# Two rows of a gated recurrent layer per core: row 0's rank product by token halves, row 1 normalised on ScalarE, decay product on two row tiles, row 1's output turned by token halves in place, last output in finer parts

### What is the reference?

```
xn = layernorm(x)                                  # x: 16 x 512 tokens x 256
delta = shifted(xn) - xn
xp  = tanh((xn + delta * mu0) @ W_x0.T)            # 5 groups of 32
mu_r, mu_w, mu_k, mu_v, mu_g = xp (per group) @ W_x2 + x_bias
r, k, v, g = (xn + delta * mu_*) @ W_*.T
w  = -exp(tanh((xn + delta * mu_w) @ W_w1.T) @ W_w2.T + b_w2)
o_t = r_t (S + bonus k_t v_t);  S = exp(w_t) S + k_t v_t      # 4 heads, 32 x 64 states
s  = (groupnorm(o) * gn_w + gn_b) * silu(g) @ W_o.T
h  = gelu(xn @ (alpha1 sign(W1)) + b1);  z = h @ (alpha2 sign(W2)) + b2   # alpha: mean |w|
out = x + s * silu(z)
```

### What does the change do?

- Row 0: `rank` is split into `rank_half` for each half of the tokens and `rank_w`; VectorE makes `delta` and `y0` half by half, ahead of row 1's statistics. `x_high` of row 0 moves behind both tanh steps on ScalarE.
- Row 1: the normalised input comes from ScalarE (`Identity` with scale `rstd` and bias `-mean*rstd`) and no longer from VectorE. `mix0`, `rank_w` and `rank` of row 1 come earlier, ahead of `alpha_in` on VectorE and of the first `ffn1` on TensorE.
- `w_proj`: two products over 64 rows each, into two banks outside `proj_ps`, in place of two over 128 rows with a zero-padded weight (`ww2_z` and `place_ww2` go).
- Output: `o_transpose`, `o_affine` and `o_gate` work on token halves and not on channel halves; row 1's goes through `back_ps` and so doesn't wait for row 0's output. Row 1's last half is made in two quarters, with three stores for the row. `keep_warm` (4 products) goes, and one of 14 `warm_up`.
- Loads: `rk` goes ahead of `w1_cols`, `w2_cols` ahead of `w1_rows`, row 1's second half ahead of `rank`, `heads` ahead of `end`; `mix` is split.
- The order of steps changes on every engine. In the front `k_proj`, `w_proj` and `r_proj` of row 0 come right behind `mus`; behind `attend` of row 1 now stand `g_proj` 0 and `ffn2` 6 too, which stood ahead of it.

```diff
@@ loads, SyncE
             do(load_x, ROW1, 0)
+            do(load_x, ROW1, 1)
             do(load_group, ROW0, "rank")
-            do(load_x, ROW1, 1)
             do(load_group, ROW0, "w")
+            do(load_group, ROW0, "rk")
             do(load_group, ROW0, "w1_cols")
-            do(load_group, ROW0, "rk")
+            do(load_group, ROW0, "w2_cols")
             do(load_group, ROW0, "w1_rows")
-            do(load_group, ROW0, "w2_cols")
...
@@ ScalarE
+            def ln_apply(n, p, h):
+                act.wait_ge(shift_ln_ready, h + 1)
+                for c in range(h * HC, (h + 1) * HC):
+                    last = act.activation(xn[:, p, c, :], xt[:, p, c, :], ACT.Identity,
+                                          bias=shift_ln[:, c:c + 1], scale=rstd[:, p, c:c + 1])
+                last.then_inc(xn_ready[p], 1)
...
-            def o_affine(n, p, a):
+            def o_affine(n, p, h):
                 once(act, gn_ready, n)
-                act.wait_ge(oT_psum[a], n)
-                act.activation(front_ps[:, a * BANK:(a + 1) * BANK], front_ps[:, a * BANK:(a + 1) * BANK], ACT.Identity,
-                               bias=gnb_s[:, a:a + 1], scale=gnw_s[:, a:a + 1]).then_inc(oT_ready[a], 1)
+                act.wait_ge(oT_psum[h], n)
+                for a in range(HB):
+                    own = by_block(o_bank(p, h))[:, a, :]
+                    last = act.activation(own, own, ACT.Identity, bias=gnb_s[:, a:a + 1], scale=gnw_s[:, a:a + 1])
+                last.then_inc(oT_ready[h], 1)
...
@@ VectorE
+            def ln_shift(n, p, h):
+                c = slice(h * HC, (h + 1) * HC)
+                dve.wait_ge(ln_rstd, 2 * p + h + 1)
+                dve.scalar_tensor_tensor(shift_ln[:, c], meanvar[:, p, c, 0], -1.0, rstd[:, p, c], ALU.mult, ALU.mult)\
+                    .then_inc(shift_ln_ready, 1)
+            def mix0_half(n, p, h):
+                landed_once(dve, "mu", n)
+                dve.wait_ge(delta_ready, h + 1)
+                lo, hi = h * HT, (h + 1) * HT
+                for a in range(HB):
+                    last = dve.scalar_tensor_tensor(y0[:, a, lo:hi], delta[:, p, a, lo:hi], mu0_s[:, a:a + 1],
+                                                    xnT[:, p, a, lo + 1:hi + 1], ALU.mult, ALU.add)
+                last.then_inc(y0_ready, 1)
...
-            def o_gate(n, p, a):
-                dve.wait_ge(oT_ready[a], n)
-                taken(dve, f"g{a}", p)
-                for m in range(HB):
-                    wait(dve, s_psum[m], p)
-                dve.tensor_tensor(og[:, a, :], front_ps[:, a * BANK:(a + 1) * BANK], sg[:, p, a, :], ALU.mult).then_inc(og_ready[a], 1)
+            def o_gate(n, p, h):
+                dve.wait_ge(oT_ready[h], n)
+                for a in range(HB):
+                    taken(dve, f"g{a}", p)
+                wait(dve, s_psum[h], p)
+                half = slice(h * HT, (h + 1) * HT)
+                dve.tensor_tensor(og[:, :, half], by_block(o_bank(p, h)), sg[:, p, :, half], ALU.mult).then_inc(og_ready[h], 1)
...
             do(ln_apply, ROW0, 1)
+            do(shift, ROW0, 0)
+            do(mix0_half, ROW0, 0)
+            do(shift, ROW0, 1)
+            do(mix0_half, ROW0, 1)
             do(ln_stats_step, ROW1, 0)
-            do(shift, ROW0, 0)
-            do(shift, ROW0, 1)
-            do(mix0, ROW0)
             do(ln_stats_step, ROW1, 1)
-            do(x_low, ROW0)
-            do(ln_apply, ROW1, 0)
-            do(ln_apply, ROW1, 1)
+            do(ln_shift, ROW1, 0)
+            do(ln_shift, ROW1, 1)
             do(mix_w, ROW0)
+            do(even_rows, ROW0)
             do(mix, ROW0, 0)
             do(mix, ROW0, 1)
+            do(mix, ROW0, 2)
             do(shift, ROW1, 0)
-            do(mix, ROW0, 2)
-            do(alpha_in, ROW0)
+            do(x_low, ROW0)
             do(shift, ROW1, 1)
             do(mix0, ROW1)
-            do(even_rows, ROW0)
             do(mix, ROW0, 3)
+            do(alpha_in, ROW0)
...
@@ TensorE
+            def rank_half(n, p, h):
+                landed_once(pe, "rank", n)
+                pe.wait_ge(y0_ready, h + 1)
+                lo, hi = h * HT, (h + 1) * HT
+                mm(front_ps[:, T + lo:T + hi], [(wx0_s[:, a, 2 * R:], y0[:, a, lo:hi]) for a in range(HB)])\
+                    .then_inc(xp_psum, 1)
...
             def w_proj(n, p):
-                once(pe, ww2_ready, n)
-                free_proj("w2", p)
-                for b in range(2):
-                    last = mm(proj_ps[:, b * HT:(b + 1) * HT], [(ww2_z[:, b, :], wt[:, p, :])])
-                last.then_inc(proj_psum, 1)
+                taken(pe, "w1", p)
+                if p == 0:
+                    pe.wait_ge(xh_ready, 2)
+                    pe.wait_ge(xnT_ready, 2)
+                    pe.wait_ge(xl_ready, 1)
+                else:
+                    pe.wait_ge(yt_ready, STEPS + W2_AFTER)
+                for j in range(2):
+                    half = slice(j * GLR, (j + 1) * GLR)
+                    last = mm(w2_banks(p)[:, j, :], [(ww2_f[half, :], wt[half, p, :])])
+                last.then_inc(w2_psum, 1)
...
             def o_proj(n, p, b):
                 landed_once(pe, "end", n)
-                for a in range(HB):
-                    pe.wait_ge(og_ready[a], n)
-                for c in range(b * HC, (b + 1) * HC):
-                    last = mm(front_ps[:, c * HID:(c + 1) * HID],
+                pe.wait_ge(og_ready[half_of(b)], n)
+                if b < 2:
+                    wait(pe, sgt_ready[b], p)
+                else:
+                    pe.wait_ge(gelu_done, MT * B)
+                for k, c in enumerate(range(*PARTS[p][b])):
+                    last = mm(s_bank(p, b)[:, k, :],
                               [(og[:, a, c * P:(c + 1) * P], wo_s[:, a, :]) for a in range(HB)])
                 last.then_inc(s_psum[b], 1)
...
@@ TensorE's order, front
             do(w_rank, ROW0)
-            do(w_proj, ROW0)
             do(mus, ROW0, 3)
-            do(ffn1, ROW0, 0)
             do(k_proj, ROW0)
-            do(rank, ROW1)
+            do(w_proj, ROW0)
+            do(r_proj, ROW0)
+            do(rank_w, ROW1)
+            do(rank, ROW1)
+            do(ffn1, ROW0, 0)
+            do(alpha_out, ROW0)
+            do(mus_w, ROW1)
+            do(diagonal, ROW0)
             do(ffn1, ROW0, 1)
-            do(mus_w, ROW1)
-            do(r_proj, ROW0)
...
@@ TensorE's order, end
             do(attend, ROW1)
+            do(g_proj, ROW1, 0)
+            do(ffn2, ROW1, 6)
+            do(ffn2, ROW1, 7)
+            do(g_proj, ROW1, 1)
+            do(o_proj, ROW0, 0)
+            do(o_transpose, ROW1, 0)
             do(o_proj, ROW0, 1)
-            do(ffn2, ROW1, 7)
-            do(o_proj, ROW0, 0)
-            do(g_proj, ROW1, 1)
             do(o_transpose, ROW1, 1)
-            do(o_transpose, ROW1, 0)
-            do(keep_warm, ROW1, 4)
             do(o_proj, ROW1, 0)
             do(o_proj, ROW1, 1)
+            do(o_proj, ROW1, 2)
```

More of the change, by code:

```diff
@@ L146, in rwkv6_gated_ffn @@
             "mu": [(mu0_s[:, :], mu0)],
-            "mix": [(wx2_s[Q * j:Q * j + R, 0, :], wx2[Q * j:Q * j + R, MW, :]) for j in range(2)] +
-                   [(wx2_s[R * g:R * g + R, 1, :], wx2[R * g:R * g + R, k, :]) for k, g in GROUP.items()] +
-                   [(xb_s[:, :, :], x_bias)],
+            "mix_w": [(wx2_s[Q * j:Q * j + R, 0, :], wx2[Q * j:Q * j + R, MW, :]) for j in range(2)] + [(xb_s[:, :, :], x_bias)],
+            "mix": [(wx2_s[R * g:R * g + R, 1, :], wx2[R * g:R * g + R, k, :]) for k, g in GROUP.items()],
             "w": [(ww1_s[:, :, :], ww1[:, :, 0:GLR]), (ww2_f[:, :], ww2), (bw2_s[:, :], b_w2)],
@@ L185, in rwkv6_gated_ffn @@
         ln_rstd = sem("ln_rstd")
-        xn_ready = sem("xn_ready")
+        shift_ln_ready = sem("shift_ln_ready")
+        xn_ready = [sem(f"xn_ready{p}") for p in range(B)]
         xnT_psum = sem("xnT_psum")
@@ L234, in rwkv6_gated_ffn @@
         on_ready = [sem(f"on_ready{b}") for b in range(2)]
[L235 to L240, removed]
+        oT_psum = [sem(f"oT_psum{h}") for h in range(2)]
+        oT_ready = [sem(f"oT_ready{h}") for h in range(2)]
+        og_ready = [sem(f"og_ready{h}") for h in range(2)]
+        s_psum = [sem(f"s_psum{b}") for b in range(3)]
+        sgt_ready = [sem(f"sgt_ready{b}") for b in range(3)]
+        out_ready = [sem(f"out_ready{b}") for b in range(3)]
         stored = sem("stored")
@@ L244, in rwkv6_gated_ffn, with part, parts_made, half_of @@
         out_tok = out.rearrange("b (c p) h -> b p c h", p=P)
-        PROJ = (("w1", 0), ("w2", 0), ("k", 0), ("r", 0), ("v0", 0), ("v1", 0), ("g0", 0), ("w1", 1), ("w2", 1),
+        PROJ = (("w1", 0), ("k", 0), ("r", 0), ("v0", 0), ("v1", 0), ("g0", 0), ("w1", 1),
                 ("g1", 0), ("k", 1), ("r", 1), ("v0", 1), ("v1", 1), ("g0", 1), ("g1", 1))
         USE = {use: i for i, use in enumerate(PROJ)}
```

(179 more changed lines are left out.)

191 lines of the change are left out of this document (92 added, 99 removed).

### What does the profiler show before the change?

One profiled execution on the slowest core, in us unless ns is written; L12 is line 12 of the kernel. 1 busy time (PEld: TensorE's weight loads), 2 busy tenths in 40 slices (PEclk: granted clock), 3 DMA queues, 4 the chain that ended last, 5 costly groups with the idle time before them and its releaser, 6 DMA issues.

```text
span 120.2 us, 2976 instructions; the slowest of 8 cores (118.2 to 120.2 us)
## 1 busy us (share of the span) xinstructions
PE 109.9 (91%) x1210; PEld 69.7 (58%) x1210; DVE 82.2 (68%) x144; ACT 59.7 (50%) x87; POOL 80.5 (67%) x74
## 2 busy tenths in 40 slices
PE   5997799795999999999999999999999999999660
PEld 4785344440457578556576665876865476885540
DVE  0748999769975366666886647425965567598991
ACT  0064048679697620643869046962439164704400
POOL 4223106853999789999699999988755929489000
PEclk9999999999999999999999999999999999999998
DMA  2989998821000000000000000000000000000045
GB/s 85 192 235 294 297 297 293 246 68 35 0 0 0 0 0 5 3 5 0 3 5 0 0 5 0 0 5 0 0 5 0 0 5 0 5 0 0 3 170 179
DMA packets 6701, 7.34 MB, mean 61 GB/s; under 512 B 2144, under 2 KB 6176, under 8 KB 6304
## 3 DMA queue, kind: packets, MB, share of 16 engines
q1 hardware_dynamic: 5968, 6.95, 19.4%
q10 hardware_dynamic: 720, 0.21, 1.1%
HBM read 6.11 MB, written 1.05 MB: 60 GB/s over the span
## 4 chain that ended last, share of the span: by engine, by line
PE 68%; DMA 12%; SPq 7%; DVE 6%; issue 3%; POOL 1%; ACT 1%; DVEq 0%; POOLq 0%
PE proj_ps L1066 19%; PE front_ps L1066 13%; PE back_ps L1066 12%; DMA vf<-in_w_rows 12%; PE ffn_ps L1066 11%; PE hid_ps L1066 10%; SPq L284 6%; DVE alpha L959 2%; SPq L334 2%; POOL hl L617 1%; PE back_ps L1250 1%; PE front_ps L1306 1%; DVE y L765 1%; DVE og L908 1%; DVE sgt L915 1%
## 5 line engine op out<-in xcount | busy, mean ns | idle before, releaser
L317 POOL TENSOR_TENSOR y<-y,xnT 128x1024 f32<-128x1024 f32 x10 | 22.6, 2261 | 4.4 <-DVE y L786 3.4
L617 POOL TENSOR_TENSOR hl<-hf,hh 128x512 f16<-128x512 f32 x16 | 19.3, 1208 | 6.2 <-ACT hf L394 6.2
L394 ACT ACTIVATE hh<-hid_ps,b_s,alpha 128x512 f16<-128x512 f32 x16 | 12.4, 778 | 13.1 <-PE hid_ps L1066 10.0
L853 DVE COPY_PREDICATED PT<-masks_s,back_ps 128x512 f32<-128x512 uint8 x12 | 10.9, 910 | 7.7 <-PE back_ps L1066 7.7
L1066 PE MATMUL proj_ps<-y,wp_s 128*128 128x512 f32 x32 | 15.6, 608 | 0.0
L1066 PE MATMUL ffn_ps<-sign,hh 128*128 128x256 f16 x64 | 14.9, 274 | 0.2 <-POOL hl L617 0.2
L866 DVE TENSOR_TENSOR Rp<-Rp,D 128x512 f32<-128x512 f32 x12 | 10.7, 889 | 6.1 <-PE back_ps L1066 6.1
L1066 PE MATMUL ffn_ps<-sign,hl 128*128 128x256 f16 x64 | 14.8, 272 | 0.0
L610 POOL TENSOR_TENSOR Kc<-Kc,D 128x256 f32<-128x256 f32 x12 | 10.7, 894 | 5.4 <-PE back_ps L1066 5.3
L394 ACT ACTIVATE hf<-hid_ps,b_s,alpha 128x512 f32<-128x512 f32 x16 | 12.4, 772 | 0.0
L1066 PE MATMUL hid_ps<-xh,sign 128*128 128x512 f16 x32 | 12.2, 381 | 0.0
(11 more groups left out here) (120 smaller groups left out, 206.8 us busy)
## 6 DMA issues: line engine op xcount, KB each, us to landing
xt<-in_x SPq DMA_DIRECT2D x4, 256.0 KB, 5.2
PT<-in_w_cols SPq DMA_DIRECT2D x1, 1024.0 KB, 9.3
vf<-in_w_rows SPq DMA_DIRECT2D x1, 1024.0 KB, 14.7
gate<-in_w_cols SPq DMA_DIRECT2D x1, 1024.0 KB, 16.4
out_y<-xt SPq DMA_DIRECT2D x4, 256.0 KB, 2.4
wp_s<-in_wv SPq DMA_DIRECT2D x1, 256.0 KB, 16.7
wp_s<-in_wg SPq DMA_DIRECT2D x1, 256.0 KB, 16.8
wo_s<-in_wo SPq DMA_DIRECT2D x1, 256.0 KB, 9.7
```

The lines of the kernel that those rows point to most:

```text
L317: eng.tensor_tensor(y[:, p, k, :, :], y[:, p, k, :, :], xnT[:, p, :, 1:T + 1], ALU.add)\
L394: last = act.activation(dst[:, m % 2, :], hid_ps[:, :], ACT.Gelu, bias=b1_s[:, m:m + 1], scale=alpha1[:, m:m + 1])
L617: pool.tensor_tensor(hl[:, m % 2, :], hf[:, m % 2, :], hh[:, m % 2, :], ALU.subtract)\
L853: dve.copy_predicated(dst, msk, src).then_inc(sel_done, 1)
```

### How long did it take before?

| | |
|---|---|
| time, median of 3 | 120.95 us |
| the profiled execution's own time | 122.04 us |
| its span on the slowest core (1); all cores | 120.2 us; 118.2 to 120.2 us |
| granted TensorE clock, all cores | 0.992 to 1.000 |
| busy: PE, PEld | 109.9 us (91%), 69.7 us (58%) |
| busy: DVE, POOL, ACT | 82.2 us (68%), 80.5 us (67%), 59.7 us (50%) |
| chain that ended last | PE 68%, DMA 12%, SPq 7%, DVE 6%, issue 3% |
| DMA | 7.34 MB, nearly all of it in the first 30 us |

### What did the forecast say?

Waits bound the front and TensorE's work in order the middle. Lead 4 us, decay product 0.5 and end 0.5, less 1 for VectorE's small steps, GpSimd and new waits, gave 4 us: 117.0 us, between 114.5 and 120.6.

### Did it help?

Change in run time: +0.62%.

| | before | after |
|---|---|---|
| time, median of 21 | 121.16 us | 121.76 us |
| ratio of the two, 95% interval | | 1.0062 (1.0037 to 1.0086) |
| slowest of the 8 spans, mean | 119.4 us (15 executions) | 119.8 us (14 executions) |
| spans of cores whose mean granted clock was 0.99 or more, mean | 118.65 us (117 of 120) | 116.24 us (38 of 112) |
| time less slowest span, mean | 1.8 us | 1.9 us |

The account below looks back on a forecast made before the run.

Parts of the forecast that it names:

- the lead: Front, TensorE: row 1's rank product starts earlier with row 0's key and receptance projections already done, worth 4 us.
- Row 1's rank product starts at 25.5 us, not 29.07: Front, TensorE: its input is made ahead of the alpha reduction on VectorE, so it starts at about 25.5 us.
- Row 0's mix: Front: starts about 1.5 us earlier, no longer behind row 1's statistics, which waited 1.54 us for their load.
- The decay product takes half: Decay products over 64 rows take half of 1.10 us each: 0.5 us twice, one in the bound stretch.
- `attend` ends 4.5 us earlier apart from moved work: Row 1's `attend` ends some 4.5 us earlier, not counting a projection of about 1.8 us and one feed-forward step.
- the cost of such waits and of GpSimd: GpSimd, at 86% of the middle, and new waits in the front take about 0.5 us off the gain.
- The end gains 0.5 us and gives 0.5 back: End: output by halves and quarters gains 0.5 us; more small VectorE steps between the rows' outputs cost 0.5 us.
- The strongest way to the other side: Late alpha load delays VectorE, GpSimd becomes the bound, end grows 1 to 2 us: 122 us; slower overall had 0.09.

### Why was the prediction wrong?

**The main cause.** The prediction said 117.0 us, a gain of 4 us; the kernel took 121.76 us. The term that it lacked, and so put at nothing, is TensorE's clock, which it took as full throughout because the profile before shows it so. The change puts row 1's mix product 2, the diagonal products (1.05 us with 4 columns each) and mix product 3 side by side at 71 to 75 us, with waits of 0.22 and 0.35 us between them; before, the diagonal products stood between dense feed-forward products. In the front it leaves a wait of 0.67 us ahead of the product that sums alpha for the second feed-forward weight, whose input GpSimd ends at 31.50 us on core 5, with row 0's 4-column products behind. Behind each of the two places the granted clock falls on some cores to 0.50, the lower level of 1.2 GHz. On core 1 that lasted from about 74 to 81 us and cost 3.4 us. A core that fell in the late place took 119.5 us where one that kept its clock took 116.24, and the slowest core sets the time. Two experiments show it from both sides: with four unused half-precision products in the waits of both places and one feed-forward step moved between the thin steps, no core fell and the time was 119.59 us, a ratio of 0.9825 (0.979 to 0.986) to before; and the old kernel with nothing but row 1's diagonal products done three times had a clock below 0.99 on 9 of 16 spans, where 3 of 120 had it without, and a ratio of 1.0266. The clock is not the whole miss: from 1.0062 to 0.9825 it is worth 2.4%, and the forecast stood at 0.967. The rest, about 1.5%, is by estimate the lead that did not come, less what the end gained beyond the forecast (both below).

**Row 1's rank product starts at 25.5 us, not 29.07: missed.** It starts at 27.08 us on core 5, and there it started at 26.99 us before. The 29.07 us and the wait for the load of alpha belong to core 1 alone, the slowest of the profile before: its alpha reduction ran at 25.05 us, on core 5 at 22.64 us, where it held nothing back, and the seven other cores started the product at 26.7 to 27.2 us. One core's late load was read as the kernel's bound. Row 0's mix, forecast 1.5 us earlier, starts 0.6 us earlier on core 5 (15.93 us against 16.53), and that did not arrive either: row 0's decay rank product (`w_rank`) starts at 20.42 us, before at 20.46 us, and now waits for ScalarE, which has taken over row 1's normalising. The lead that is left is one of order, a projection of 1.98 us done earlier against a feed-forward step of 0.97 us done later: 1.0 us in place of 4.

**The decay product takes half: right, near enough.** It takes 0.70 us in place of 1.10, 0.4 us in the bound stretch as against 0.5.

**`attend` ends 4.5 us earlier apart from moved work: missed.** On core 5 it ends 2.85 us earlier (98.76 against 101.61), and 2.6 us of that is work that was only moved behind it (a projection of 1.73 us and a step of 0.87 us). The 1.0 and 0.4 us went into new waits of TensorE: 0.67 us for the alpha sums, 0.2 and 0.4 us around row 1's mix products. The prediction had put the cost of such waits and of GpSimd at 0.5 us.

**The end gains 0.5 us and gives 0.5 back: missed, low.** On core 5 the time from the end of `attend` to the end of the span grew by 0.3 us (16.9 to 17.2) though it holds 2.6 us more work, so the end itself gained 2.3 us. Before, all 3.73 us of row 1's output products started behind its last gate, for which TensorE idled 0.94 us; now half of them (1.89 us at 108.31 us) run ahead of it (109.81 us), and the rest is followed by quarter-sized steps. This is nearly the whole of the 2.4 us that cores gain which keep their clock. It was read off the two traces; no run took the end alone.

**The strongest way to the other side was the wrong one.** The prediction named a late alpha, GpSimd as a bound and a longer end, for 122 us. The time is near by luck. The first gelu does start 5.5 us later on core 5 (32.34 us against 26.84), but row 0's levels start 3.1 us earlier (36.93 against 40.06) and the end got shorter for its work: cores that keep their clock are 2.4 us faster, so none of the three made the time.

**The clock's two levels.** Within core 1's fall every stretch from 75 to 81 us has a granted clock of 0.50, those from 71 to 74 us and behind 81.5 us have 1.00, and mixtures stand only where a stretch holds a change. The Trainium skill, page "TensorE: Matmul & The Clock Gate", section "What's actually happening", has these two levels as 1.2 and 2.4 GHz and says that they follow how busy TensorE has lately been; the levels agree. Waits of 0.22 and 0.35 us stood ahead of the late fall. The page's section "A second HAM failure mode: psum-queue depth-cycling" tells of frequent short pauses between groups of products that make the clock swing; that fits the changed kernel only in part, as there were two such waits, and the old kernel with three times the diagonal products fell with none (75.91 to 78.54 us on one of its cores). The case in "HAM oscillation — how this bites in real kernels", a long idle wait for a load, is not this one: the longest wait ahead of a fall was 0.67 us.

**Left open.** Cores 2 and 5 ran the same rows to within 0.02 us up to mix product 3 (74.18 and 74.20 us), and one fell and the other did not; so the order makes a fall possible and doesn't decide which core takes it. In the old kernel 4-column products are enough when there are three times as many; what part the waits and the 32-row products have in the changed kernel, with the usual number, was not separated. The changed kernel itself was not measured again beside the experiments, each of which is a ratio to the kernel before measured beside it. And the time lies 1.8 us above the slowest span before, 1.9 us after, but 2.5 and 2.7 us in two of the kernels with unused products; no row shows why.

### What carries over to other kernels?

When a reordering of an already full TensorE is weighed, list what it puts side by side: steps of few columns, or of few rows with short waits between them, can cost the clock on some of the cores, and with a metric of the slowest core some is enough. Spread them among dense steps, or fill the waits, and check with the clock of every core, since the busy share shows nothing. And before a wait of the profiled core is taken as the kernel's bound, look at the same wait on another core.

### What did the hardware show that was not expected?

A fall is not a small thing beside its cause: waits of 0.57 us in all and 1.05 us of 4-column products were followed by about 7 us at half the clock and a loss of 3.4 us. The busy share did not announce it: 2.78 of 3.00 us ahead of the fall and 3.00 in it, in the middle of a kernel that is 93% busy. Nor does it need a wait: in the old kernel 2.77 us of 4-column products with no wait around them were enough. The other engines could not make up for it: ScalarE's wait for the next hidden product is 7.3 us on core 1 and 4.3 us on core 5, VectorE's for the next level 2.9 and 1.2 us, and the spans of the cores that fell there end 3.3 us later on average.
